# A two-term-split graph attention kernel: finer waits for x^T, an earlier rounding, and a sum ahead of a mask

**Trace summary.** The page is one execution under the profiler, slowest core; times in us unless marked ns, Lnnn a source line. Parts: engine busy times, 40 slices in busy tenths (PEclk is TensorE's granted clock), DMA queues, the critical chain, the costliest instruction groups (busy, mean ns, idle before and its releaser), DMA issues.

```text
span 149.4 us, 2180 instructions; the slowest of 8 cores (147.7 to 149.4 us)
## 1 busy us (share of the span) xinstructions
PE 142.5 (95%) x640; PEld 117.5 (79%) x640; DVE 98.0 (66%) x163; ACT 65.1 (44%) x109; POOL 13.9 (9%) x38
## 2 busy tenths in 40 slices
PE   6999999999999999999999999999999999999960
PEld 6988888887788888688888888878888888888840
DVE  0466478679999996794856947988337427538422
ACT  3344693679966535037153372893320220221001
POOL 2000000000000000000000000000041441340621
PEclk9999888899999999999999999999999999999996
DMA  2999993000000440049670440000002433221021
GB/s 78 230 259 173 293 237 141 2 0 0 0 0 4 114 167 0 2 140 245 196 247 19 140 140 7 0 0 0 0 0 72 140 75 102 109 70 70 32 111 72
DMA packets 6636, 13.77 MB, mean 92 GB/s; under 512 B 736, under 2 KB 1248, under 8 KB 6624
## 3 DMA queue, kind: packets, MB, share of 16 engines
q1 hardware_dynamic: 6480, 13.50, 31.7%
q10 hardware_dynamic: 144, 0.13, 0.3%
HBM read 11.53 MB, written 2.10 MB: 91 GB/s over the span
## 4 chain that ended last, share of the span: by engine, by line
PE 93%; DVE 2%; issue 2%; ACT 1%; POOL 0%; DVEq 0%; ACTq 0%; POOLq 0%
PE ps L331 27%; PE ps L333 27%; PE ps L332 27%; PE ps L347 4%; PE ps L354 2%; PE ps L381 2%; PE ps L357 2%; DVE b_lo L869 1%; PE ps L395 1%; PE ps L388 1%; PE ps L400 1%; DVE stats L931 0%; DVE probs L877 0%; DVE xt_raw L1068 0%; ACT b_hi L593 0%
## 5 line engine op out<-in xcount | busy, mean ns | idle before, releaser
L331 PE MATMUL ps<-b_hi 128*128 128x512 f32 x64 | 25.0, 391 | 0.0
L333 PE MATMUL ps<-b_hi,b_lo 128*128 128x512 f32 x64 | 24.9, 389 | 0.0
L332 PE MATMUL ps<-b_lo,b_hi 128*128 128x512 f32 x64 | 24.9, 389 | 0.0
L897 DVE TENSOR_TENSOR b_lo<-probs,b_hi 128x1024 fp32r<-128x1024 f32 x8 | 9.8, 1224 | 13.6 <-ACT b_hi L655 13.6
L655 ACT CAST b_hi<-probs 128x1024 fp32r<-128x1024 f32 x8 | 8.4, 1050 | 21.0 <-PE ps L333 20.9
L331 PEld LDWEIGHTS ps<-b_hi 128*128 128x128 f32 x64 | 12.0, 188 | 2.8 <-issue 0.3
L333 PEld LDWEIGHTS ps<-b_hi,b_lo 128*128 128x128 f32 x64 | 12.0, 188 | 2.6
L332 PEld LDWEIGHTS ps<-b_lo,b_hi 128*128 128x128 f32 x64 | 12.0, 188 | 2.4
L331 PE MATMUL ps<-w_hi,xt_hi 128*128 128x512 f32 x32 | 13.0, 406 | 0.0
L333 PE MATMUL ps<-w_hi,xt_lo 128*128 128x512 f32 x32 | 13.0, 406 | 0.0
L332 PE MATMUL ps<-w_lo,xt_hi 128*128 128x512 f32 x32 | 13.0, 406 | 0.0
(11 more groups left out here) (125 smaller groups left out, 276.7 us busy)
## 6 DMA issues: line engine op xcount, KB each, us to landing
xt_raw<-adj_t SPq DMA_DIRECT2D x8, 512.0 KB, 3.7
xt_raw<-x_t SPq DMA_DIRECT2D x8, 256.0 KB, 11.7
xt_raw<-x SPq DMA_DIRECT2D x8, 256.0 KB, 3.7
out<-xt_raw SPq DMA_DIRECT2D x8, 256.0 KB, 2.0
probs<-wk_t SPq DMA_DIRECT2D x4, 256.0 KB, 5.4
probs<-w SPq DMA_DIRECT2D x4, 256.0 KB, 10.8
probs<-wq_t SPq DMA_DIRECT2D x2, 256.0 KB, 6.9
probs<-wq_t SPq DMA_DIRECT2D x3, 128.0 KB, 5.4
```

Of the source, the lines that this page charges most:

```text
L331: pe.matmul(dst, left[0], right[0], start=first, stop=False, skip_group_check=onto)
L332: pe.matmul(dst, left[0], right[1], start=False, stop=False, skip_group_check=onto)
L333: return pe.matmul(dst, left[1], right[0], start=False, stop=last, skip_group_check=onto)
L897: nc.vector.tensor_tensor(p_lo[:, n % 2, :, :], probs[:, :, tile(n)], p_hi[:, n % 2, :, :].bitcast(F32), ALU.subtract).then_inc(p_split, 1)
```

**Timings so far.**

| | before |
|---|---|
| time, median of 3 runs | 149.66 us (149.54 to 150.91) |
| the profiled execution's own time; its span on the slowest core | 150.95 us; 149.4 us |
| spans of the 8 cores | 147.7 to 149.4 us |
| TensorE (PE) busy | 142.5 us (95%) |
| VectorE (DVE), ScalarE (ACT) busy | 98.0 us (66%), 65.1 us (44%) |
| chain that ended last: PE, DVE, issue, ACT | 93%, 2%, 2%, 1% |
| 29.6 to 52.7 us: PE busy, granted clock | 23.05 us of 23.10, 1.00 |
| 52.7 to 61.6 us: PE busy, granted clock | 8.63 us of 8.90, 1.00 |
| step from matmul to matmul, back to back, in both stretches | 0.23 us |
| first group: start of the last matmul of T3, of R22 | 59.58 us, 60.94 us |
| last matmul of T2, to the start of E's store | 56.86 us, 57.34 us |

**Task.**

```python
def _L0_gnn_ref(feature, graph, weight, wq, wk):
    output = jnp.einsum('bni,io->bno', feature, weight)
    q = jnp.einsum('bni,io->bno', feature, wq)
    k = jnp.einsum('bni,io->bno', feature, wk)
    alpha = jnp.einsum('bno,bmo->bnm', q, k)
    alpha = jnp.maximum(alpha, 0.0) * (graph != 0).astype(alpha.dtype)
    alpha = jax.nn.softmax(alpha, axis=1)
    return jnp.einsum('bnm,bmo->bno', alpha, output)
x = _layernorm(x + _L0_gnn_ref(x, adj, weight, wq, wk), axis=-1)   # x: (8, 1024, 512) f32, weights 512 x 512
```

**Patch.** TensorE's wait for both x^T tiles ahead of the projection's T4 product becomes one wait for each tile, at the first matmul that reads it. ScalarE rounds the first half of T4's operand before it stores E of the first group, where it did so after. In the first group only, VectorE sums C22 before it masks C11, where the mask came first.

```diff
                 for k in range(KH):
+                    if c == 0 and r == T4:
+
+                        pe.wait_ge(xt_split, KT + k + 1)
                     if c == 0 and r in (T1, T2, T3, R22):
...
-            pe.wait_ge(xt_split, KT + KH)
             for c in range(KH):
                 q_product(q_t3_ps, T4, c, True, q_t3_done)
...
             copy_p1(0)
             store_p5(0)
+            split_b(T4, 0)
             store_e(0)
-            split_b(T4, 0)
             split_b(T4, 1)
...
+                if i == 0:
+
+                    form_c22(i)
                 dve.wait_ge(c11_done, i + 1)
                 dve.wait_ge(graph_loaded[0], DMA * (i + 1))
                 mask(upper, half(0), group_ps[i][0], c11_masked)
-                form_c22(i)
+                if i > 0:
+                    form_c22(i)
                 form_c12(i)
```

**After the run.** New time over old: 0.9938, so faster.

| | before | after |
|---|---|---|
| time, median of 9 runs each | 149.66 us (149.30 to 150.91) | 148.76 us (148.46 to 149.46) |
| ratio, with its 95% interval | | 0.9938 (0.9912 to 0.9964) |
| span of the 8 cores in the profiled execution | 147.7 to 149.4 us | 146.8 to 147.0 us |

The kernel became 0.9 us faster, with an interval of 0.5 to 1.3 us (0.0036 and 0.0088 of 149.66).

What follows compares the result with a forecast made beforehand. The prediction took TensorE to bound the kernel where the change acts, with a matmul every 0.23 us but for two gaps; 149.66 - 0.21 - 0.45 = 149.0 us, range 148.6 to 149.6.

Steps and rivals of the forecast that it cites:

- The two gaps, and that they add up: TensorE at the projection's T4 and first group's T4: waits for the second x^T tile and C22, both removed, gains summed.
- Their size: Late start of T4's first matmul: 0.21 us at the projection, 0.45 us in the first group.
- How the second gap closes: First group: early T4 rounding ends near 59.1, C22's sum no longer waits for the mask; T4's 0.45 us goes.
- When the sum of C22 starts: VectorE, first group: when the T3 product is in, near 59.85, 0.84 us sooner than 60.69.
- E's store: First group, moved behind T4's early rounding: delayed only some 0.1 us, less than its slack.
- The stated way to end slower: E's store held up behind T4's rounding; T4's sum a microsecond later gives about 150.3 us; slower by over 1%: 0.03.
- That the lead is kept: Later groups follow TensorE in both orders and keep what is won, 0.21 and 0.45 us.

**Why the prediction was right, and where it was short.**

The kernel went from 149.66 to 148.76 us because two waits of TensorE, the engine that nearly everything else waits for, were taken away, and hardly anything took their place: the projection's T4 product no longer waited for the second x^T tile (it starts 0.23 us behind the matmul ahead of it, before 0.44), and the first group's T4 no longer waited for the sum of C22 (0.23 us, before 0.68). In the traces of core 0 the two stretches around them became 0.33 and 0.52 us shorter, the 18.82 us between them grew by 0.05, and the 79.47 us behind them stayed as long to the hundredth. With the finer wait for x^T alone the mean span of a core fell by 0.38 us, with the two edits of the first group alone by 0.53 us, and with both gaps closed by 0.85 us.

- **The two gaps, and that they add up.** Right. The prediction took the projection's T4 product to wait for the second x^T tile, and the first group's T4 to wait for C22. With the finer wait for x^T alone only the first gap was gone; with the two other edits alone only the second.
- **Their size.** This step failed by a part: the prediction counted 0.21 and 0.45 us, the late start of one matmul each. The stretches lost 0.33 and 0.52 us. Behind either wait the second matmul also came late, 0.31 us after the first instead of 0.23, and the rest is spread over the next steps by hundredths. With 0.85 us, less the 0.05 us given back, in place of 0.66 us the sum is 148.86 us, against 148.76 us measured; the forecast of 149.0 lay 0.24 us above. The times cannot tell these two sums apart, as their interval for the gain is 0.5 to 1.3 us; the spans can.
- **How the second gap closes.** The prediction had the early rounding and the early sum work together. In fact either closes the gap: without the sum ahead of the mask the mask ran in the time that VectorE spent waiting for the T3 product, and without the early rounding T4's rest was still ready 0.30 us before that product let the sum start. Both kernels took 0.9933 of the time before, as the whole change does within its interval.
- **When the sum of C22 starts.** The prediction had it start when the T3 product is in, 0.84 us sooner than before, at 59.85 on the time scale of the trace before. What bounds it was right, the time was not: it started 0.57 us after the start of T3's last matmul (58.06 and 57.49), which is 60.15 on that scale, 0.54 us sooner. It was still early enough, but only just: T4's weight load, which waits for it, came 0.11 us ahead of its matmul, and in the stream before the wait 0.22 us.
- **E's store.** The prediction allowed it 0.1 us of delay. It had none: 0.48 us after T2's last matmul before and after. The stated way to end slower, a T4 sum too late for ScalarE, did not come about; its price of about 150.3 us does not follow from the rows either, as a full microsecond on top of 149.0 makes 150.0.
- **That the lead is kept.** Right behind the second gap, by the 79.47 us on both sides. Between the gaps 0.05 us of the first gap's 0.33 us was lost at the first product of the first group, which the prediction did not count.
- **The clock.** The profiled executions differ by more than the change: in that of before the granted clock was 0.90 from 6 to 34.4 us, ahead of all edits, and 1.00 after. In 21 further runs of the kernel before the median clock was 0.996, as in those of the kernels with parts of the change (0.995 to 0.996), and the gain was there all the same. So the wider distance of the two traces lies ahead of the edits, in the stretch with the lower clock, and is not the gain.

The extra 0.08 us at a restart goes with the late weight load. The Trainium skill, page "TensorE: Matmul & The Clock Gate", section "Step-by-step: what each phase is for", says that TensorE's reorder window pulls weight loads ahead of matmuls in flight, so that one load runs while the matmul before it does. The trace agrees: in the running stream a load started 0.22 us ahead of its matmul (60.72 and 60.94), and behind the wait 0.03 us ahead (61.59 and 61.62). Behind a late load the second matmul came 0.34 us after that load each time, before at 39.25 and 39.59 and at 61.59 and 61.93, and after at 50.78 and 51.12, where the load was 0.08 us ahead and the second matmul only 0.03 us late. That the lost head start is what the 0.08 us pays for fits these rows; no run here varied it alone.

**What to carry to other kernels.**

On an engine that issues back to back, measure a gap over the whole stretch, from the last instruction ahead of the wait to one well behind it: here the late start of one matmul showed 0.21 and 0.45 us, the stretch 0.33 and 0.52 us. Where two edits are meant to free one wait, ask of each whether it alone suffices: here the wait ended at the next thing in line, the T3 product, with either. Follow the engine to its next wait as well: what was won ahead of it can be lost there in part, here 0.05 of 0.33 us. And compare two traces from a point ahead of the change, since one execution's clock can move everything behind it by more than the change does.

**What was not expected of the hardware.**

The granted clock in the execution of before fell in a stretch in which TensorE had no idle time in the records (6 to 34.4 us, 28.40 us busy of 28.40, mean clock 0.90): it was 0.81 from 18 to 24 us and 1.00 again from 30 us on. The kernel with the finer wait for x^T alone, also 28.40 us busy there, was granted 1.00. The changed instructions come after this stretch in the program, and no run here shows why the clock fell.
